# Turning V in the bank of the rows, in two halves, with a new order of calls on three engines

## The chip, the core and the metric

The kernel runs on one core of a Trainium2 chip. The metric is the device time of one execution in microseconds (us), median of several runs. Time before: 935.91 us (3 runs, 935.36 to 937.05).

## The reference

One layer of a graph network on 100,000 nodes of 64 channels with 25,000 edges sorted by their target. What is computed, cut to what matters:

```python
h = maximum(layernorm(x), 0)                       # 100000 x 64
m = h @ weight[0]
msg = concat([m[dst] * ew, m[src] * ew, (edge_attr[:, :3] @ W_e + b_e) * ew]) @ W_pre + b_pre
mean, mean_sq, mn, mx = segment sums, minima and maxima of msg over dst
std = sqrt(relu(mean_sq - mean * mean) + 1e-5)
agg = concat([mean, mn, mx, std]); amp = log(deg + 1) / avg_log
out = concat([m, agg, agg * amp, agg * amp / amp]) @ W_post + b_post
r = sigmoid(i_r + h_r); z = sigmoid(i_z + h_z); n = tanh(i_n + r * h_n)   # GRU, from out and h
return x + (1 - z) * n + z * h
```

Nearly all nodes have no edge, so `out` is for them a fixed linear function of h. The kernel computes the GRU of every node that way (the dense part), and for the last edge of each target a second result from the real sums (the edge part), which it then writes over the dense one.

## The kernel before, in words

The work goes in 25 blocks. Block b has 4096 nodes (four chunks of 1024, each a tile of 128 partitions by 512, two nodes' channels stacked over the partitions) and 1024 edges (eight tiles of 128, two halves of four tiles). The last block is half as long. There is no scheduler: each engine has its own `step(i)` in which the calls stand in an order written out by hand, and semaphores join them. In step i, `p` is the block before (its edges are being finished) and `n` the one after (its rows and edges are being started).

The dense part of one chunk c, with the engine that does it:

- ACT `scale_rows` (8 instructions, tile XN): layer norm of the rows; PE `rows_in`: four 128x128 transposes into the PSUM bank TIN; ACT `take_h`: TIN through Relu to HT.
- PE `gates`: four products of HT with DW into the four banks of GATE (0 is r, 1 is z, 2 and 3 are the two parts of n). ACT `gate_r` (tile SR), `gate_z` (in place), DVE `reset_n` (tile T, L647) and `input_n` (tile U, L656), ACT `gate_n` (tile NN), DVE `keep_old` (ZH) and `take_new` (ZN).
- PE `rows_out`: ZH and ZN turned back and summed in the bank TOUT; DVE `add_x` (L683): TOUT plus X to OUT. SP stores OUT when all four chunks are there, and then loads the next X.

The edge part of a block:

- POOL gathers the edges' rows (`gather`, L440, 16 indirect DMAs per block, two blocks ahead), and scatters results (L455, 8 per block).
- DVE `edge_stats` (L585), `centre_edges` (EC), `rstd`, `weights`, `weighted` (tile V, L631).
- PE `turn_v`: eight transposes of V into EP, a pair of PSUM banks; ACT `take_v`: EP to VTS, two halves; PE `messages`: VTS by QW plus ATT by WAUG, into EP; ACT `messages`: EP to H (copy and square).
- DVE `scan` (L699 sums in S, L702 maxima in MX), `means`; ACT `squares_of_means` (M); DVE `variances`, `variances_up`; ACT `roots` (tile MST through Sqrt, then SD, with a table load on either side).
- in the next block's step: PE `post` (16 products MST and MX by ROWP into EP), DVE `post_scaled`, `post_sum` (HO), PE `turn_ho`, ACT `take_ho` (HOT), PE `edge_gates` (two halves, into EP), ACT `edge_gates_rz` (RZ), DVE `edge_reset_n` (TG, L735), `edge_input_n` (UG, L740), ACT `edge_gate_n` (NG), DVE `edge_mix_less`, `_times`, `_plus` (DG), POOL `finish` (RES, L450: DG plus XG).
- DVE `keep_h` (L637) multiplies EC by RSTD into HO for the later mixing.

EP thus serves, in turn, V transposed, the messages, the post products, HO transposed and the edge gates. TIN serves the rows alone, four times a block. All ACT calls go through one helper and carry its line, L1061.

Of the kernel before, what the change touches and what calls it, by code (L numbers as in the profile page):

```python
# [29 lines left out]
P = 128  # L30
# [81 lines left out]
def gnn_kernel(nc, x, gidx, keys, key_b, attr_r, by_row, by_channel, biases, b_pre, deg_hist, ident, out):  # L112
# [4 lines left out]
    with ctx:  # L117
# [177 lines left out]
        def halves_of(b):  # L295
            return tiles_of(b) // TH
# [258 lines left out]
        def _(dve):  # L555
# [202 lines left out]
            def step(i, new=True, old=True):  # L758


                p, n = i.next(-1), i.next()
                reset_n(i, 0)
                input_n(i, 0)
                if old:
                    add_x(p, 3)
                keep_old(i, 0)
                take_new(i, 0)
                scan(i, 0)
                scan(i, 1)
                keep_h(i)  # L770
                reset_n(i, 1)
                if new:
                    edge_stats(n)
                input_n(i, 1)
                if new:
                    row_stats(n, 0)
                keep_old(i, 1)
                take_new(i, 1)
                if old:
                    post_scaled(p)  # L780
                if new:
                    row_stats(n, 1)
                if old:
                    post_sum(p)
                means(i)
                if new:
                    row_stats(n, 2)
                reset_n(i, 2)
                variances(i)
                input_n(i, 2)  # L790
                variances_up(i)
                if old:
                    edge_reset_n(p, 0)
                keep_old(i, 2)
                if old:
                    edge_input_n(p, 0)
                if new:
                    row_stats(n, 3)
                add_x(i, 0)
                if new:  # L800
                    centre_edges(n)
                    rstd(n)
                    shifts(n)
                take_new(i, 2)
                if new:
                    weights(n)
                if old:
                    edge_reset_n(p, 1)
                    edge_input_n(p, 1)
                add_x(i, 1)  # L810
                if new:
                    weighted(n)
                reset_n(i, 3)
                input_n(i, 3)
                keep_old(i, 3)
                if old:
                    edge_mix_less(p)
                    edge_mix_times(p)
                take_new(i, 3)
                if old:  # L820
                    edge_mix_plus(p)
                add_x(i, 2)

            def zeros():
                for to, value in ((WAUG, 0.0), (ONESB, 1.0), (SW, 0.0), (CARRY, 0.0)):
# [233 lines left out]
        def _(act):  # L1059
# [130 lines left out]
                    cols = slice(HALF * h, HALF * h + HALF)  # L1190
                    act_on(to[:, cols], of[:, cols], ACT.Copy).then_inc(copied, 1)

            def take_v(i):
                halves_out(i, VTS, q["vt_done"], q["qk_done"], q["vt_copied"], halves_of(i))

            def take_ho(b, halves=2, of=EP):
                halves_out(b, HOT, q["t3_done"], q["g_done"], q["t3_copied"], halves, of)

            def step(i, new=True, old=True):
                p, n = i.next(-1), i.next()  # L1200
                gate_n(i, 0)
                messages(i, 0)
                take_h(i, 1)
                messages(i, 1)
                scale_rows(i, 2)
                gate_z(i, 1)
                gate_r(i, 1)
                take_h(i, 2)
                gate_n(i, 1)
                scale_rows(i, 3)  # L1210
                gate_r(i, 2)
                if old:
                    take_ho(p)
                squares_of_means(i)
                gate_z(i, 2)
                take_h(i, 3)
                if old:
                    edge_gates_rz(p, 0)
                gate_n(i, 2)
                roots(i, new)  # L1220
                gate_r(i, 3)
                if old:
                    edge_gates_rz(p, 1)
                if new:
                    scale_rows(n, 0)
                gate_z(i, 3)
                if old:
                    edge_gate_n(p, 0)
                if new:
                    take_h(n, 0)  # L1230
                if old:
                    edge_gate_n(p, 1)
                gate_n(i, 3)
                if new:
                    take_v(n)
                    gate_r(n, 0)
                    scale_rows(n, 1)
                    gate_z(n, 0)

            b0, b1 = At(None, 0), At(None, 1)  # L1240
# [16 lines left out]
            first_roots(True)  # L1257
            take_h(b0, 3)
            gate_n(b0, 2)
            take_v(b0)  # L1260
            gate_r(b0, 3)
            gate_z(b0, 3)
            gate_n(b0, 3)
# [9 lines left out]
            take_h(b1, 0)  # L1273
            gate_r(b1, 0)
            gate_z(b1, 0)
            take_v(b1)
# [27 lines left out]
        def _(pe):  # L1304
# [30 lines left out]
            def counts_by_tile():  # L1335
# [3 lines left out]
                tr(EP[:, 0:half], CNT_T[:, 0, :], ID[0:half, 0:half])  # L1339
                tr(EP[:, P:P + half], CNT_T[:, 1, :], ID[0:half, 0:half]).then_inc(q["products"], 1)  # L1340

            def rows_in(i, c):
                if c >= chunks_of(i):
                    return

                pe.wait_ge(q["xn_scaled"], i.times(CHUNKS, c + 1))
                wait(pe, q["td_copied"], i.times(CHUNKS, c))
                for k in range(4):
                    g = GC * c + 2 * k
                    last = tr(TIN[:, P * k:P * k + P], XN[i.par][:, g:g + 2, :].rearrange("p g c -> p (g c)"), ID[:, :])  # L1350
                last.then_inc(q["td_done"], 1)
# [75 lines left out]
            def step(i, new=True, old=True):  # L1427
                p, n = i.next(-1), i.next()
                messages(i, 0)
                rows_in(i, 1)  # L1430
                messages(i, 1)
                gates(i, 1)
                rows_in(i, 2)
                if old:
                    post(p, i)
                gates(i, 2)
                if old:
                    turn_ho(p)
                rows_in(i, 3)
                if old:  # L1440
                    edge_gates(p, 0)
                rows_out(i, 0)
                gates(i, 3, (0, 2))
                if old:
                    edge_gates(p, 1)
                rows_out(i, 1)
                gates(i, 3, (3, 1))
                rows_out(i, 2)
                if new:
                    rows_in(n, 0)  # L1450
                    turn_v(n)
                    gates(n, 0, (0, 2))
                    gates(n, 0, (3, 1))
                rows_out(i, 3)

            b0, b1 = At(None, 0), At(None, 1)
            run_starts()
# [10 lines left out]
            rows_in(b0, 3)  # L1468
            rows_out(b0, 1)
            gates(b0, 3)  # L1470
            turn_v(b0)
            rows_out(b0, 2)
            pe.wait_ge(q["wau_loaded"], 16)
            messages(b0, 0)
# [3 lines left out]
            counts_by_tile()  # L1478
            gates(b1, 0)
            pe.wait_ge(q["counts_copied"], 1)  # L1480
            turn_v(b1)
            pe.wait_ge(q["post_weights"], 1)
            pe.wait_ge(q["bias_loaded"], 32)
            step(At(None, 1))
# [1 line left out]
                step(At(None, k))  # L1486
            def last_step(i, p):

                pe.wait_ge(q["vt_copied"], i.times(2, halves_of(i)))
# [78 lines left out]
```

## Time and profile before

| what | us |
|---|---|
| median of 3 runs | 935.91 |
| the profiled execution, its own time | 935.87 |
| its span, first to last instruction | 934.0 |
| outside the span | 1.87 |
| granted TensorE clock, mean of the span | 0.977 |
| busy: DVE, PE, ACT, POOL | 840.4, 805.1, 779.0, 659.9 |

The share of the busy time is over the whole span. The middle of the span is a repetition: one step of about 35 us for each of the blocks, with the granted clock at 1.00 (the full 2.4 GHz). Before it lie some 73 us of preparation and the first block, behind it the half block and the last scatters. In the rows further down, a start is in us from the start of the span; the time of an instruction runs to its end, so that on one engine the next may start a little (0.06 to 0.08 us) before it.

### The profile page before, as it was taken

To read this page: it belongs to the slowest core of one execution; us is meant where nothing else is said; L and a number is where in the kernel's file an instruction comes from. 1 tells how busy PE (TensorE), PEld (TensorE's weight loads), DVE (VectorE), ACT (ScalarE), POOL (GpSimd) and SP (SyncE) were. 2 spreads that over 40 slices of the span, in tenths; PEclk is the share of its full clock that TensorE was granted. 3 is DMA by queue.
4 is the path that set the end of the run, shared out by engine and by line. 5 is a ranking of instruction groups with operands and counts; after the bars stand their busy time and mean duration, and the time that the engine had idled before them with its cause. 6 is when DMAs were issued, how large, how long until landed. Compare 5 with 4: busy or idle time off the path is not lost. (4 is left out here: it accounts for less than half of the span.)

```text
span 934.0 us, 13455 instructions
## 1 busy us (share of the span) xinstructions
PE 805.1 (86%) x3753; PEld 503.3 (54%) x3801; DVE 840.4 (90%) x1694; ACT 779.0 (83%) x1618; POOL 659.9 (71%) x641
## 2 busy tenths in 40 slices
PE   3838889999999999999999999999999999999970
PEld 2424565565565565565565565565565565565650
DVE  6887999999999999999999999999999999999860
ACT  3886888988988988988988988988988988989850
POOL 7787477777777777777777777777777777762144
PEclk9969999999999999999999999999999999999995
DMA  4723254254254254254354354254254354352210
GB/s 156 193 83 120 77 188 127 90 186 127 93 188 129 92 189 128 94 190 128 97 188 129 96 188 128 100 185 129 99 186 128 100 186 128 100 183 89 101 74 25
DMA packets 46220, 121.77 MB, mean 130 GB/s; under 512 B 14790, under 2 KB 17932, under 8 KB 40130
## 3 DMA queue, kind: packets, MB, share of 16 engines
q1 hardware_dynamic: 26894, 102.01, 31.8%
q0 software_dynamic: 18816, 18.07, 8.1%
q10 hardware_dynamic: 436, 0.83, 0.2%
q8 instruction: 31, 0.51, 0.2%
q14 instruction: 43, 0.35, 0.1%
HBM read 82.24 MB, written 39.86 MB: 131 GB/s over the span
## 5 line engine op out<-in xcount | busy, mean ns | idle before, releaser
L440 POOL DMA_INDIRECT XG<-in_x,GIDX x392 | 405.7, 1035 | 120.2 <-issue 112.7
L1361 PE MATMUL GATE<-HT,DW 128*128 128x512 f32 x784 | 368.5, 608 | 17.9 <-ACT HT L1061 16.1
L1061 ACT ACTIVATE XN<-X,SHIFT,RSTD 128x64 f32<-128x64 f32 x784 | 270.2, 434 | 4.7 <-DVE SHIFT L618 4.1
L455 POOL DMA_INDIRECT out<-RES,FIRST_SIDX x196 | 211.3, 1078 | 73.0 <-issue 58.3
L1361 PEld LDWEIGHTS GATE<-HT,DW 128*128 128x128 f32 x784 | 138.7, 192 | 174.6 <-issue 97.3
L1061 ACT ACTIVATE NN<-U,DB 128x512 f32<-128x512 f32 x98 | 71.1, 726 | 66.8 <-DVE U L656 66.6
L1424 PE MATMUL EP<-SW,HOT 128*128 128x256 f32 x384 | 98.5, 379 | 1.2
L606 DVE BATCH_NORM_STATS2 STATS<-X 128x6 f32<-128x128 f32 x392 | 85.9, 285 | 6.4 <-DMA X<-in_x 6.4
L1370 PE MATMUL TOUT<-ID,ZH 128*128 128x128 f32 x392 | 60.6, 277 | 29.3 <-DVE OUT L683 29.3
L647 DVE SCALAR_TENSOR_TENSOR T<-GATE,DB,SR 128x512 f32<-128x512 f32 x98 | 73.1, 746 | 12.7 <-ACT SR L1061 11.4
L1370 PEld LDWEIGHTS TOUT<-ID,ZH 128*128 128x128 f32 x392 | 45.3, 141 | 71.5 <-issue 66.7
L1424 PEld LDWEIGHTS EP<-SW,HOT 128*128 128x128 f32 x384 | 73.2, 191 | 13.4 <-issue 0.3
L450 POOL TENSOR_TENSOR RES<-DG,XG 128x512 f32<-128x512 f32 (+1 forms) x25 | 31.1, 1246 | 69.6 <-DVE DG L756 69.6
L1061 ACT ACT_TABLE_LOAD x57 | 73.1, 1283 | 4.0 <-issue 3.1
L656 DVE TENSOR_TENSOR U<-T,GATE 128x512 f32<-128x512 f32 x98 | 67.2, 685 | 9.0 <-DVE T L647 1.0
L1401 PE MATMUL EP<-ROWP,MST 128*128 128x128 f32 x384 | 74.8, 276 | 0.0
L1402 PE MATMUL EP<-ROWP,MX 128*128 128x128 f32 x384 | 74.2, 275 | 0.0
L1061 ACT ACTIVATE GATE<-GATE,DB 128x512 f32<-128x512 f32 x98 | 63.6, 649 | 6.0 <-PE GATE L1361 5.4
L672 DVE SCALAR_TENSOR_TENSOR ZN<-GATE,NN 128x512 f32<-128x512 f32 x98 | 67.0, 684 | 1.4 <-ACT NN L1061 1.4
L699 DVE TENSOR_TENSOR_SCAN S<-SEG,S,H 128x512 f32<-128x512 f32 x48 | 61.1, 1272 | 7.5 <-ACT H L1061 7.3
L1061 ACT ACTIVATE SR<-GATE,DB 128x512 f32<-128x512 f32 x98 | 66.8, 681 | 1.2 <-PE GATE L1361 0.9
L665 DVE TENSOR_TENSOR ZH<-HT,GATE 128x512 f32<-128x512 f32 x98 | 66.5, 678 | 0.3 <-ACT GATE L1061 0.3
(193 smaller groups left out, 1350.9 us busy)
## 6 DMA issues: line engine op xcount, KB each, us to landing
SEG<-seg_rows SPq DMA_DIRECT2D x25, 1536.0 KB
out<-OUT SPq DMA_DIRECT2D x24, 1024.0 KB, 5.0
X<-in_x SPq DMA_DIRECT2D x23, 1024.0 KB
parked<-RES SPq DMA_DIRECT2D x25, 256.0 KB
XG<-in_x,GIDX POOLq DMA_INDIRECT x392
out<-RES,FIRST_SIDX POOLq DMA_INDIRECT x196
ATT<-attr_rows SPq DMA_DIRECT2D x75, 30.0 KB
X<-in_x SPq DMA_DIRECT2D x3, 512.0 KB, 8.1
```

The source lines that it names most:

```text
L440: pool.indirect_dma_start(XG[b.slot][:, t, w, :], None, x, bass.IndirectOffsetOnAxis(GIDX[:, at:at + 1], 0)).then_inc(gathered[b.slot], 16)
L455: pool.indirect_dma_start(out, bass.IndirectOffsetOnAxis(index[:, at + t:at + t + 1], 0), results[:, t, :], None, bounds_check=bound, oob_ ...
L606: last = dve.bn_stats(STATS[:, k, :, :].rearrange("p w k -> p (w k)"), X[b.par][:, 2 * k:2 * k + 2, :].rearrange("p g c -> p c g"))
L647: making("t", stt(T[:, :], GATE[:, 2, :], DB[:, 2:3], SR[c % 2][:, :], ALU.add, ALU.mult))
L656: tt(U[c % 2][:, :], T[:, :], GATE[:, 3, :], ALU.add).then_inc(q["t_u"], 1)
L672: stt(ZN[c % 2][:, :], GATE[:, 1, :], 1.0, NN[c % 2][:, :], ALU.subtract, ALU.mult, reverse0=True)\
L1061: return act.activation(out_, in_, func, **kw)
L1361: mm(GATE[:, g, :], DW[:, g, :], HT[c % 2][:, :], start=True, stop=True).then_inc(q["gates_done"], 1)
L1370: last = mm(TOUT[:, P * k:P * k + P], part[c % 2][:, P * k:P * k + P], ID[:, :], is_transpose=True, start=part is ZH and k == 0, stop=part ...
L1401: mm(to[:, t, :], sums_of(b)[:, cols], OW1[:, 0:P], start=True, stop=False)
L1402: last = mm(to[:, t, :], MX[b.par][:, cols], OW2[:, 0:P], start=False, stop=True)
L1424: last = mm(to[:, t, :], HOT[:, cols], SW[:, :], start=False, stop=t % 2 == 1, skip_group_check=True)
```

## The change

1. V is turned in TIN and no longer in EP, four tiles at a time. The second half can be turned only when ACT has copied the first out of TIN, and the next rows can be turned only when both halves are out. `take_v` and `turn_v` get a half as argument, `messages` of half h waits for half h alone, and the wait of `turn_v` for EP (for the edge gates' last reader, `gru_u`) moves to `messages`.
2. The order of the calls in `step` is another on DVE, ACT and PE. The scans are the same instructions.
3. In the first blocks and in `last_step` the calls are adapted (two halves in place of one call). SP's list is the same; POOL's differs by line numbers alone.

The core of the diff (of the reordered lists the new DVE and PE ones):

```diff
-            def take_v(i):
-                halves_out(i, VTS, q["vt_done"], q["qk_done"], q["vt_copied"], halves_of(i))
+            def take_v(i, h):
+                if h >= halves_of(i):
+                    return
+                act.wait_ge(q["vt_done"], i.times(2, h + 1))
+                wait(act, q["qk_done"], i.times(2))
+                act_on(VTS[:, HALF * h:HALF * h + HALF], TIN[:, :], ACT.Copy).then_inc(q["vt_copied"], 1)
...
+            def turned_copied():
+                if rows_turned[0]:
+                    pe.wait_ge(q["td_copied"], rows_turned[0])
+                if halves_turned[0]:
+                    pe.wait_ge(q["vt_copied"], halves_turned[0])
...
-                wait(pe, q["td_copied"], i.times(CHUNKS, c))
+                turned_copied()
+                rows_turned[0] += 1
...
-            def turn_v(i):
+            def turn_v(i, h):
+                if h >= halves_of(i):
+                    return
                 pe.wait_ge(q["norm_done"], i.times(1, 1))
-                wait(pe, q["gru_u"], i.next(-2).times(2, 2))
-                tiles_turned(V, q["vt_done"], tiles_of(i))
+                turned_copied()
+                halves_turned[0] += 1
+                for t in range(TH):
+                    last = tr(TIN[:, P * t:P * t + P], V[:, TH * h + t, :], ID[:, :])
+                last.then_inc(q["vt_done"], 1)
...
-                pe.wait_ge(q["vt_copied"], i.times(2, halves_of(i)))
+                wait(pe, q["gru_u"], i.next(-2).times(2, 2))
+                pe.wait_ge(q["vt_copied"], i.times(2, h + 1))
```

The new order of a step, in full:

```
DVE: add_x(p,3) keep_h(i) reset_n(i,0) edge_stats(n) keep_old(i,0) input_n(i,0) scan(i,0) take_new(i,0) scan(i,1)
     centre_edges(n) row_stats(n,0) keep_old(i,1) reset_n(i,1) add_x(i,0) input_n(i,1) means(i) post_scaled(p)
     take_new(i,1) post_sum(p) reset_n(i,2) variances(i) input_n(i,2) variances_up(i) row_stats(n,1..3)
     keep_old(i,2) take_new(i,2) rstd(n) weights(n) shifts(n) add_x(i,1) edge_reset_n(p,0) edge_input_n(p,0)
     reset_n(i,3) add_x(i,2) input_n(i,3) weighted(n) keep_old(i,3) edge_reset_n(p,1) edge_input_n(p,1)
     take_new(i,3) edge_mix_less(p) edge_mix_times(p) edge_mix_plus(p)
ACT: messages(i,0) messages(i,1) take_h(i,1) gate_n(i,0) scale_rows(i,2) gate_z(i,1) take_h(i,2) gate_r(i,1)
     scale_rows(i,3) gate_n(i,1) gate_r(i,2) squares_of_means(i) gate_z(i,2) take_ho(p) take_h(i,3) gate_n(i,2)
     roots(i) edge_gates_rz(p,0) gate_r(i,3) scale_rows(n,0) gate_z(i,3) edge_gates_rz(p,1) take_h(n,0)
     gate_n(i,3) edge_gate_n(p,0) edge_gate_n(p,1) gate_r(n,0) scale_rows(n,1) take_v(n,0) take_v(n,1) gate_z(n,0)
PE:  messages(i,0) messages(i,1) rows_in(i,1) gates(i,1) rows_in(i,2) rows_out(i,0) post(p) gates(i,2) turn_ho(p)
     rows_in(i,3) rows_out(i,1) edge_gates(p,0) gates(i,3) rows_out(i,2) edge_gates(p,1) rows_in(n,0)
     gates(n,0,(0,2)) turn_v(n,0) rows_out(i,3) gates(n,0,(3,1)) turn_v(n,1)
```

Three places of it as they stand on the engines. On DVE, the end of a step and the start of the next, before (DG is the edge mix, OUT the dense result, T and U the two parts of the new-state input, S and MX the scans, HO what `keep_h` writes):

```order
L745 TENSOR_TENSOR DG<-HO,NG 128x512
L750 TENSOR_TENSOR DG<-DG,RZ 128x512
L672 SCALAR_TENSOR_TENSOR ZN<-GATE,NN 128x512
L756 TENSOR_TENSOR DG<-DG,NG 128x512
L683 TENSOR_TENSOR OUT<-X,TOUT 128x512
L647 SCALAR_TENSOR_TENSOR T<-GATE,DB,SR 128x512
L656 TENSOR_TENSOR U<-T,GATE 128x512
```

and now:

```order
L745 TENSOR_TENSOR DG<-HO,NG 128x512
L750 TENSOR_TENSOR DG<-DG,RZ 128x512
L756 TENSOR_TENSOR DG<-DG,NG 128x512
L683 TENSOR_TENSOR OUT<-X,TOUT 128x512
L637 SCALAR_TENSOR_TENSOR HO<-EC,RSTD 128x8x64
L647 SCALAR_TENSOR_TENSOR T<-GATE,DB,SR 128x512
L585 BN_STATS STATS<-XG 128x6 x8
L665 TENSOR_TENSOR ZH<-HT,GATE 128x512
L656 TENSOR_TENSOR U<-T,GATE 128x512
```

The three operations on DG stand in a row, HO comes right behind the last of them and one OUT, the statistics of the gathered rows have moved from behind the scans to ahead of them, and T and U are apart. On PE, the turn of a step, before (TIN rows, EP with V turned, the gates, the last rows out, the messages):

```order
L1350 MATMUL TIN<-ID,XN 128x128 x4
L1376 MATMUL EP<-ID,V 128x128 x8
L1361 MATMUL GATE<-HT,DW 128x512 x4
L1370 MATMUL TOUT<-ID,ZH 128x128 x4
```

and now:

```order
L1360 MATMUL TIN<-ID,XN 128x128 x4
L1371 MATMUL GATE<-HT,DW 128x512 x2
L1397 MATMUL TIN<-ID,V 128x128 x4
L1380 MATMUL TOUT<-ID,ZH 128x128 x4
L1380 MATMUL TOUT<-ID,ZN 128x128 x4
L1371 MATMUL GATE<-HT,DW 128x512 x2
L1397 MATMUL TIN<-ID,V 128x128 x4
L1408 MATMUL EP<-VTS,QW 128x512
L1409 MATMUL EP<-ATT,WAUG 128x512
```

The turn of V is in two pieces, with the last rows out and two gates between them, and the messages follow the second at once. On ACT the same place, now (before, VTS came from EP ahead of SR and XN, and the two halves of H had HT between them):

```order
L1056 ACTIVATE SR<-GATE,DB 128x512
L1056 ACTIVATE XN<-X,SHIFT,RSTD 128x64 x8
L1056 ACTIVATE VTS<-TIN 128x512 x2
L1056 ACTIVATE GATE<-GATE,DB 128x512
L1056 ACTIVATE H<-EP 64x512 x4
L1056 ACTIVATE HT<-TIN 128x512
```

VTS has moved behind the scaling of eight row groups, and all of H comes ahead of the next HT.

## Rows read from the trace of the kernel before

**Rows 1.** Busy time of the engines over 19 repetitions: length, PE, PEld, DVE, ACT, POOL
```profile
148.00:813.00 665.00, 613.38 (x2889) 383.74 (x2926) 633.31 (x1254) 591.37 (x1236) 504.15 (x475) 1.00 0.43 137
```

**Rows 2.** Timeline of POOL: the finish of a block, and two gathers
```profile
148.01 1.26 POOL L450 TENSOR_TENSOR RES<-DG,XG 128x512 f32<-128x512 f32 x1 [1.20 <-DVE DG L756]
...
813.21 1.26 POOL L450 TENSOR_TENSOR RES<-DG,XG 128x512 f32<-128x512 f32 x1 [1.20 <-DVE DG L756]
...
425.83 1.13 POOL L440 DMA_INDIRECT XG<-in_x,GIDX  x1 [0.30 <-issue]
...
434.71 1.90 POOL L440 DMA_INDIRECT XG<-in_x,GIDX  x1 [0.30 <-issue]
```

**Rows 3.** Waits of DVE and ACT over the same 19 repetitions: total, times, longest
```profile
DVE MST L716 <- ACT M L1061: 8.0, 19, 0.4
DVE T L647 <- ACT SR L1061: 7.0, 19, 0.4
DVE S L699 <- ACT H L1061: 4.9, 18, 0.3
...
ACT NN L1061 <- DVE U L656: 54.2, 38, 2.5
ACT HOT L1061 <- PE EP L1376: 14.9, 19, 0.8
```

**Rows 4.** Timeline of DVE in one repetition: start, time, instruction
```profile
403.00 0.75 DVE L647 SCALAR_TENSOR_TENSOR T<-GATE,DB,SR 128x512 f32<-128x512 f32 x1 [0.37 <-ACT SR L1061]
403.66 1.65 DVE L585 BATCH_NORM_STATS2 STATS<-XG 128x6 f32<-128x128 f32 x8
...
420.85 0.42 DVE L735 TENSOR_TENSOR TG<-EP,RZ 128x256 f32<-128x256 f32 x1
421.31 0.42 DVE L740 TENSOR_TENSOR UG<-TG,EP 128x256 f32<-128x256 f32 x1
...
423.38 0.74 DVE L647 SCALAR_TENSOR_TENSOR T<-GATE,DB,SR 128x512 f32<-128x512 f32 x1
424.26 0.69 DVE L656 TENSOR_TENSOR U<-T,GATE 128x512 f32<-128x512 f32 x1
```

**Rows 5.** Timeline of ACT in the same repetition
```profile
415.59 1.28 ACT L1061 ACT_TABLE_LOAD   x1
...
419.64 0.69 ACT L1061 ACTIVATE SR<-GATE,DB 128x512 f32<-128x512 f32 x1
...
420.70 2.75 ACT L1061 ACTIVATE XN<-X,SHIFT,RSTD 128x64 f32<-128x64 f32 x8
423.36 0.64 ACT L1061 ACTIVATE GATE<-GATE,DB 128x512 f32<-128x512 f32 x1
```

**Rows 6.** Timeline of PE in the same repetition: first of 16 post products, and four gates
```profile
402.22 0.41 PE L1401 MATMUL EP<-ROWP,MST 128*128 128x128 f32 x2
...
405.82 3.60 PE L1361 MATMUL GATE<-HT,DW 128*128 128x512 f32 x8
```

**Rows 7.** Timeline ahead of the repetitions, DVE's scans and POOL beside the first
```profile
54.64 1.60 DVE L699 TENSOR_TENSOR_SCAN S<-SEG,H 128x512 f32<-128x512 f32 x1
...
57.85 1.28 DVE L699 TENSOR_TENSOR_SCAN S<-SEG,S,H 128x512 f32<-128x512 f32 x1
...
54.55 0.61 POOL L512 TENSOR_TENSOR W<-W,KLF 128x200 f32<-128x200 f32 x1
```

**Rows 8.** Busy time by stretch, as in rows 1; last two columns DMA share and GB/s
```profile
427.90:428.50 0.60, 0.60 (x2) 0.00 (x0) 0.60 (x2) 0.60 (x4) 0.34 (x1) 1.00 0.01 0
...
440.00:441.00 1.00, 1.00 (x10) 1.00 (x10) 1.00 (x4) 0.05 (x1) 0.69 (x2) 1.00 0.06 18
```

**Rows 9.** Timeline of SP's queue: the store of a block's result
```profile
430.77 0.34 SPq L377 DMA_DIRECT2D out<-OUT  x1
```

**Rows 10.** Timeline of DVE in the step of block 1: its wait for X
```profile
90.00 0.88 DVE L606 BATCH_NORM_STATS2 STATS<-X 128x6 f32<-128x128 f32 x4 [1.26 <-DMA X<-in_x]
```

More of the change, by code:

```diff
@@ L761, in step @@
                 p, n = i.next(-1), i.next()
-                reset_n(i, 0)
-                input_n(i, 0)
                 if old:
                     add_x(p, 3)
[L766 to L769, printed above, removed]
                 keep_h(i)
-                reset_n(i, 1)
+                reset_n(i, 0)
                 if new:
                     edge_stats(n)
-                input_n(i, 1)
+                keep_old(i, 0)
+                input_n(i, 0)
+                scan(i, 0)
+                take_new(i, 0)
+                scan(i, 1)
                 if new:
+                    centre_edges(n)
                     row_stats(n, 0)
                 keep_old(i, 1)
+                reset_n(i, 1)
+                add_x(i, 0)
+                input_n(i, 1)
+                means(i)
+                if old:
+                    post_scaled(p)
                 take_new(i, 1)
                 if old:
[L780 to L783, printed above, removed]
                     post_sum(p)
-                means(i)
-                if new:
-                    row_stats(n, 2)
                 reset_n(i, 2)
@@ L791, in step @@
                 variances_up(i)
+                if new:
+                    row_stats(n, 1)
+                    row_stats(n, 2)
+                    row_stats(n, 3)
+                keep_old(i, 2)
+                take_new(i, 2)
+                if new:
+                    rstd(n)
+                    weights(n)
+                    shifts(n)
+                add_x(i, 1)
                 if old:
                     edge_reset_n(p, 0)
-                keep_old(i, 2)
-                if old:
                     edge_input_n(p, 0)
+                reset_n(i, 3)
+                add_x(i, 2)
+                input_n(i, 3)
                 if new:
[L798 to L806, printed above, removed]
+                    weighted(n)
+                keep_old(i, 3)
                 if old:
@@ L809, in step @@
                     edge_input_n(p, 1)
[L810 to L815, printed above, removed]
+                take_new(i, 3)
                 if old:
@@ L818, in step @@
                     edge_mix_times(p)
-                take_new(i, 3)
-                if old:
                     edge_mix_plus(p)
-                add_x(i, 2)
             def zeros():
@@ L1200, in step @@
                 p, n = i.next(-1), i.next()
+                messages(i, 0)
+                messages(i, 1)
+                take_h(i, 1)
                 gate_n(i, 0)
-                messages(i, 0)
-                take_h(i, 1)
-                messages(i, 1)
                 scale_rows(i, 2)
                 gate_z(i, 1)
+                take_h(i, 2)
                 gate_r(i, 1)
-                take_h(i, 2)
+                scale_rows(i, 3)
                 gate_n(i, 1)
-                scale_rows(i, 3)
                 gate_r(i, 2)
+                squares_of_means(i)
+                gate_z(i, 2)
                 if old:
                     take_ho(p)
-                squares_of_means(i)
-                gate_z(i, 2)
                 take_h(i, 3)
+                gate_n(i, 2)
+                roots(i, new)
                 if old:
                     edge_gates_rz(p, 0)
-                gate_n(i, 2)
-                roots(i, new)
                 gate_r(i, 3)
-                if old:
-                    edge_gates_rz(p, 1)
                 if new:
@@ L1227, in step @@
                 if old:
-                    edge_gate_n(p, 0)
+                    edge_gates_rz(p, 1)
                 if new:
                     take_h(n, 0)
+                gate_n(i, 3)
                 if old:
+                    edge_gate_n(p, 0)
                     edge_gate_n(p, 1)
-                gate_n(i, 3)
                 if new:
-                    take_v(n)
                     gate_r(n, 0)
                     scale_rows(n, 1)
+                    take_v(n, 0)
+                    take_v(n, 1)
                     gate_z(n, 0)
@@ L1259, in _ @@
             gate_n(b0, 2)
-            take_v(b0)
+            take_v(b0, 0)
+            take_v(b0, 1)
             gate_r(b0, 3)
@@ L1275, in _ @@
             gate_z(b1, 0)
-            take_v(b1)
+            take_v(b1, 0)
+            take_v(b1, 1)
             act.wait_ge(q["post_added"], 1)
@@ L1340, in counts_by_tile @@
                 tr(EP[:, P:P + half], CNT_T[:, 1, :], ID[0:half, 0:half]).then_inc(q["products"], 1)
+            rows_turned, halves_turned = [0], [0]
+            def turned_copied():
[3 more added lines that the diff above has]
+                    pe.wait_ge(q["vt_copied"], halves_turned[0])
             def rows_in(i, c):
@@ L1429, in step @@
                 messages(i, 0)
+                messages(i, 1)
                 rows_in(i, 1)
-                messages(i, 1)
                 gates(i, 1)
                 rows_in(i, 2)
+                rows_out(i, 0)
                 if old:
@@ L1439, in step @@
                 rows_in(i, 3)
+                rows_out(i, 1)
                 if old:
                     edge_gates(p, 0)
-                rows_out(i, 0)
                 gates(i, 3, (0, 2))
+                gates(i, 3, (3, 1))
+                rows_out(i, 2)
                 if old:
                     edge_gates(p, 1)
-                rows_out(i, 1)
-                gates(i, 3, (3, 1))
-                rows_out(i, 2)
                 if new:
                     rows_in(n, 0)
-                    turn_v(n)
                     gates(n, 0, (0, 2))
+                    turn_v(n, 0)
+                rows_out(i, 3)
+                if new:
                     gates(n, 0, (3, 1))
-                rows_out(i, 3)
+                    turn_v(n, 1)
             b0, b1 = At(None, 0), At(None, 1)
@@ L1470, in _ @@
             gates(b0, 3)
-            turn_v(b0)
+            turn_v(b0, 0)
+            turn_v(b0, 1)
             rows_out(b0, 2)
@@ L1480, in _ @@
             pe.wait_ge(q["counts_copied"], 1)
-            turn_v(b1)
+            turn_v(b1, 0)
+            turn_v(b1, 1)
             pe.wait_ge(q["post_weights"], 1)
@@ L1487, in last_step @@
             def last_step(i, p):
-                pe.wait_ge(q["vt_copied"], i.times(2, halves_of(i)))
+                pe.wait_ge(q["gru_u"], i.next(-2).times(2, 2))
                 post(p, None)
```

## The prediction, made before the changed kernel was run

> **What bounds the kernel now.** I read first the busy time over the repetitions, then the waits there, then one repetition on each engine. The finish of a block on POOL recurs 19 times between 148.01 and 813.21 us [rows 2]: the period is 665.2 / 19 = 35.0 us, and it hardly varies. Per period DVE is busy 633.31 / 19 = 33.3 us, PE 32.3, ACT 31.1 [rows 1]. So DVE is nearly the bound, with PE and ACT close behind, at full clock. The waits say what is left: DVE waits for ACT at three places, (8.0 + 7.0 + 4.9) / 19 = 1.05 us a period [rows 3], for the squares M, for SR of chunk 1, and for the first H. ACT waits 54.2 + 14.9 over 19, 3.6 a period, for U and for the turned HO: its own work is 35.0 - 3.6 = 31.4. POOL waits 1.20 a period for the last DG [rows 2]: it needs 33.8, though it counts as busy for only 504.15 / 19 = 26.5, since each issue has 0.30 of untold time ahead of it. No single engine can thus be pushed under 33.7 or so, and the change can win 1.2 us a period at most.
>
> **The change, part by part.**
>
> *Work.* PE, ACT and DVE get no instruction more or less in a repetition. V's eight transposes and two copies are the same in TIN as in EP.
>
> *DVE's own need.* A T followed at once by its U costs 424.26 - 423.38 = 0.88 to the next start; with something between, 403.66 - 403.00 = 0.66 [rows 4]. Before, two of four chunks had T and U adjacent; now none: -2 x 0.22 = -0.44. An adjacent TG and UG costs 0.46 [rows 4], against 0.34 apart; one such pair before, two now: +0.12. For DG behind DG I take the same 0.12; one such pair before, two now: +0.12. So DVE needs 35.0 - 1.05 - 0.44 + 0.24, about 33.75.
>
> *The round of the engines.* I laid out one period: zero is the start of `add_x(p,3)` on DVE; every call starts when its engine is free and its inputs are there (0.05 after the producer's end), with the times from start to start that the rows show: about 0.60 for a 128x512 on DVE and ACT, 0.9 for a gate, 2.65 for eight XN, 4.05 from the first table load to behind the second [rows 5], 3.6 for `post` and for four gates [rows 6]. On ACT:
> - H starts at 3.3 and takes 2.4, HT(1) ends at 6.3. PE's gates of chunk 1 end at 10.1; ACT, done with NN and XN at 9.6, waits 0.5 for z(1).
> - HT, SR, XN, NN to 15.1. PE has done `rows_out` and `post` at 15.0 and starts the gates of chunk 2: SR(2) waits 0.9, to 16.0. M to 17.6, z(2) waits 1.0 for the fourth gate, at 18.65.
> - HOT, HT(3), NN(2) to 21.4, the roots with their two table loads to 25.4, RZ to 26.0. DVE stands at TG from 25.7: **a new wait** of 0.4 on DVE.
> - SR(3), XN, z(3), RZ, HT, NN(3) to 31.6, where DVE waits about 0.1 to 0.2 for ZN(3), then does DG three times to 34.3. NG, SR, XN to 35.3.
> - VTS half 0 to 35.9; PE turns half 1 (0.6) and ACT waits 0.7: **the price of the one bank**. VTS half 1, z(0), and H starts again at 37.7.
>
> That is a period of 37.7 - 3.3 = 34.4. ACT's sum says the same: 31.4 of work, and waits of 0.5 + 0.9 + 1.0 + 0.7 = 3.1, together 34.5. DVE's sum too: 33.75 plus 0.4 at TG, 0.15 at ZN and 0.15 for TOUT of chunk 2, 34.45. The old waits go: M is read at 18.1 and is there at 17.7, SR(1) at 12.7 and there at 11.9, H at 4.8 and there at 4.5. These margins are small, and what is late next is SD (24.1, wanted at 24.4) and RZ.
>
> *HO beside POOL's finish.* POOL's RES starts 0.1 after the last DG and takes 1.26 [rows 2]. In the new order DVE does one OUT there (from PSUM) and then HO from EC and RSTD, both in SBUF, where before only instructions with one input from PSUM stood beside RES. The one place in this trace with a DVE instruction of two SBUF inputs beside a POOL arithmetic instruction is the first scan, 1.60 us against 1.28 for a later one [rows 7]. So HO costs 0 to 0.85 more a period (from its start at 0.6 to the end of RES at 1.45). I take the whole 0.85, as the one row shows a delay; but in the layout DVE is ahead of ACT and PE at that place. Moved through it, the 0.85 delays SD by 0.3 and the end of the period by 0.1 to 0.2. The period becomes 34.5. The Trainium skill, SBUF — State Buffer, section "Who interferes with whom", states that a VectorE instruction with two SBUF inputs contends with a GpSimd instruction that reads SBUF, and that the one issued second blocks fully. By that rule the 0.85 is paid; without it the period would be the 34.4 above. The trace's one case, 0.32 us on a scan, agrees in sign.
>
> *Statistics of gathered rows, moved 8 us forward.* They now stand 1.8 us behind the last DG. The last gather issue of that block ends 1.20 before the last DG's end (425.83 + 1.13 = 426.96, and RES at 428.16) and its packets are over by 427.9 [rows 2, 8], 0.9 later. At a period of 34.5 POOL's lead shrinks from 1.20 to 0.7, the data is there 0.2 after the DG, with 1.6 to spare: cost 0.
>
> *SP's transfers.* The store of OUT and the load of X start with the last OUT of a block, which moves from 2.2 us behind the start of the old step to 0.7. Their burst is over 9.5 us after they are issued (18 GB/s from 440.0 [rows 8], the store issued at 430.8 [rows 9]). X is wanted at 11.3, the store's end at 13.4: cost 0. In block 1, where DVE waited 1.26 us for X [rows 10], the load starts 3 us sooner: -1.3.
>
> *Ends.* In the first two blocks the turn of V in one bank adds ACT's 0.6 and PE's 0.6; in block 1 H follows 0.8 to 1.2 later: +1.2. In the last step the fourth gate comes 0.5 later: +0.5.
>
> **Sum**, against the profiled execution (935.87, which is 0.04 under the median and so stands for it): 23 steps x (34.5 - 35.0) = -11.5, +1.2, -1.3, +0.5: -11.1, so **924.8 us**, 1.2% less.
>
> **The rivals.**
> - *A: as laid out*, periods of 34.2 to 34.8, 918 to 931 us. For it: three sums meet. Chance 0.54.
> - *B: the waits are smaller than laid out* and DVE's and POOL's needs (33.75 and 33.8) decide. 23 x 1.2 = 27.6 less: 908. For it: HO's delay may be nothing and several of the waits on PE are 0.5 to 1.0 and depend on each other. Against it: the one-bank round of V is certain. Chance 0.16.
> - *C: the small margins fail.* Ten handovers a period at 0.1 where I took 0.05 give 34.9 or 35.0, and nothing is won: 934 to 936. Chance 0.13, about half of it within 0.2% (1.9 us, about what a measurement of this kernel can tell from no change).
> - *D: POOL becomes the bound*, slower than before. Its issues are sometimes long for no reason of their own: 1.90 against 0.95 at 434.71, in each period, 1.13 at 425.83 [rows 2], at places that depend on what DVE does beside them. The place is `edge_stats`, now ahead of both scans: if POOL's period passes 35.0, that is 1.2 more than 33.8, every microsecond of it reaches DVE. Two more issues at 1.90 make 33.8 + 1.9 = 35.7: 23 x 0.7 = +16, 952 us. Against it: the same number of issues, and on the average over a period the same DVE work beside them. Chance 0.17.
>
> **How the numbers follow.** Faster by over 0.2%: A, B and half of C, 0.76; the same: 0.06; slower: D and a little of C, 0.18. The likeliest case gives 924.8, rounded to 925. The range goes from 909 (most of B) to 940 (C and the mild part of D).
>
> **What would show it.** Right: POOL's finishes 34.5 apart; DVE waits for RZ at TG about 0.4 a period, none for M or SR(1); ACT waits 0.7 between the two VTS and some 2.4 for PE's gates; HO lasting up to 1.5 instead of 0.69; POOL's wait for DG at 0.7. Wrong: DVE waiting for gathers at L585 or for X (D), DVE without waits (B), or ACT waiting for H's messages, so that the scans wait again (C).

## The result, and the profile after

| what | us |
|---|---|
| median of 4 runs (1002.29 to 1011.39) | 1004.69 |
| the kernel before beside it, median of 4 | 936.48 |
| ratio, with its 95% interval | 1.0747 (1.0701 to 1.0792) |
| the profiled execution, its own time | 1011.39 |
| its span | 1009.4 |
| granted clock, mean of the span | 0.935 |

The change makes the kernel 7.5% slower. The forecast was 925.0, with a range of 909 to 940.

The first look is at the waits of the changed kernel over 730 us of its repetitions, from 150 to 880 us (total, times, longest), which answer to [rows 3]:

```profile
DVE STATS L585 <- DMA XG<-in_x,GIDX: 67.5, 9, 8.8
...
POOL RES L450 <- DVE DG L756: 51.7, 9, 7.3
...
ACT GATE L1056 <- PE GATE L1371: 42.3, 38, 2.2
...
ACT VTS L1056 <- PE TIN L1397: 15.4, 19, 0.8
...
DVE MST L711 <- PE EP L1418: 7.8, 16, 1.2
```

DVE waits 9 times, in every second block, for a gather. The page's costliest groups give it over the whole span (busy, mean ns of one, then idle before and its releaser): 88.7 us, which is more than the 75.5 by which this execution is longer than the one of before.

```profile
L585 DVE BATCH_NORM_STATS2 STATS<-XG 128x6 f32<-128x128 f32 x196 | 40.6, 278 | 88.7 <-DMA XG<-in_x,GIDX 88.7
```

**One such place, on three engines.** DVE's timeline (start, time, instruction, idle before it):

```profile
267.48 0.68 DVE L683 TENSOR_TENSOR OUT<-X,TOUT 128x512 f32<-128x512 f32 x1
268.08 0.68 DVE L637 SCALAR_TENSOR_TENSOR HO<-EC,RSTD 128x512 f32<-128x512 f32 x1
268.68 0.75 DVE L647 SCALAR_TENSOR_TENSOR T<-GATE,DB,SR 128x512 f32<-128x512 f32 x1
278.21 1.66 DVE L585 BATCH_NORM_STATS2 STATS<-XG 128x6 f32<-128x128 f32 x8 [8.78 <-DMA XG<-in_x,GIDX]
...
311.21 0.68 DVE L683 TENSOR_TENSOR OUT<-X,TOUT 128x512 f32<-128x512 f32 x1
311.81 1.38 DVE L637 SCALAR_TENSOR_TENSOR HO<-EC,RSTD 128x512 f32<-128x512 f32 x1
...
345.98 0.68 DVE L683 TENSOR_TENSOR OUT<-X,TOUT 128x512 f32<-128x512 f32 x1
```

SP's queue issues the store of OUT and the load of X as soon as that OUT is done:

```profile
268.19 0.35 SPq L377 DMA_DIRECT2D out<-OUT  x1
268.58 0.43 SPq L352 DMA_DIRECT2D X<-in_x  x1
```

POOL's timeline has its block finishes, to be read against [rows 2], with the last gather of the block ahead of them:

```profile
232.89 1.27 POOL L450 TENSOR_TENSOR RES<-DG,XG 128x512 f32<-128x512 f32 x1 [6.04 <-DVE DG L756]
...
268.69 0.95 POOL L440 DMA_INDIRECT XG<-in_x,GIDX  x1 [0.30 <-issue]
269.66 1.28 POOL L450 TENSOR_TENSOR RES<-DG,XG 128x512 f32<-128x512 f32 x1
...
303.11 0.94 POOL L440 DMA_INDIRECT XG<-in_x,GIDX  x1 [0.30 <-issue]
311.38 1.26 POOL L450 TENSOR_TENSOR RES<-DG,XG 128x512 f32<-128x512 f32 x1 [7.33 <-DVE DG L756]
...
348.16 1.27 POOL L450 TENSOR_TENSOR RES<-DG,XG 128x512 f32<-128x512 f32 x1
```

What is to be seen:
- Where POOL waited for nothing between two finishes, they lie 269.66 - 232.89 = 36.77 and 348.16 - 311.38 = 36.78 apart. It needed 33.8 before. So it is two microseconds behind the period in which DVE works, 345.98 - 311.21 = 34.77.
- Being late, it issues the last gather at 268.69, behind the store and the load. DVE wants it at 269.4 and gets it at 278.21.
- That wait of 8.8 gives POOL time to catch up: POOL needs only 311.38 - 7.33 - 269.66 = 34.4 for this block, as DVE stands still in part of it; the next last gather is issued at 303.11, the finish then waits 7.33 for DVE, and the block after starts with both side by side. In it POOL falls 2 behind again. Hence every second block.

The busy time by stretch shows how long the burst lasts (last three columns: granted clock, DMA share, GB/s):

```profile
268.00:269.00 1.00, 1.00 (x3) 0.19 (x1) 1.00 (x3) 1.00 (x3) 0.69 (x2) 1.00 0.00 0
269.00:270.00 1.00, 0.89 (x6) 0.69 (x6) 0.43 (x1) 0.19 (x2) 0.97 (x2) 1.00 0.99 385
270.00:271.00 1.00, 1.00 (x4) 0.48 (x3) 0.00 (x0) 1.00 (x2) 0.94 (x1) 1.00 1.11 426
271.00:272.00 1.00, 1.00 (x5) 0.35 (x4) 0.00 (x0) 0.99 (x3) 0.79 (x1) 1.00 0.97 238
272.00:273.00 1.00, 0.48 (x5) 0.24 (x3) 0.00 (x0) 0.96 (x3) 0.69 (x2) 1.00 0.93 246
273.00:274.00 1.00, 0.00 (x0) 0.00 (x0) 0.00 (x0) 0.97 (x2) 0.69 (x2) 1.00 1.00 360
274.00:275.00 1.00, 0.90 (x2) 0.30 (x2) 0.00 (x0) 0.04 (x1) 0.70 (x2) 1.00 0.99 377
275.00:276.00 1.00, 0.22 (x1) 0.00 (x0) 0.00 (x0) 0.00 (x0) 0.92 (x1) 1.00 0.92 336
276.00:277.00 1.00, 0.00 (x0) 0.00 (x0) 0.00 (x0) 0.00 (x0) 0.77 (x1) 0.80 0.84 266
277.00:278.00 1.00, 0.00 (x0) 0.00 (x0) 0.00 (x0) 0.00 (x0) 0.69 (x2) 0.50 0.23 49
```

The 2 MB of store and load fill the DMA engines from 269 to 277, and the gather, issued 0.5 behind the store and 0.1 behind the load, is there about 1 us after they thin out. The same gather landed 0.9 after its issue when the queues were empty [rows 2, 8]. The Trainium skill, DMA: Bandwidth & Descriptors, section "Queues, rings and completion order", says that a transfer's completion signal goes out on each DMA engine only behind every earlier write of that engine, whichever queue it came from; the 8.6 us from the end of this issue (269.64) to 278.21 agree. No run here separates this ordering from a plain sharing of the DMA engines with the 2 MB.

The last columns also show a second loss: with PE idle the granted clock goes to 0.80 and then 0.50 (1.2 GHz). Over 730 us of the repetitions it is 0.95 in the mean, where it was 1.00 [rows 1].

**Why POOL needs 3 us more.** It issues the same 16 gathers and 8 scatters. Between the finishes at 393.16 and 428.16 of before, the 24 issues take 25.25 in sum; between 311.38 and 348.16 here they take 28.19. The difference of 2.9 accounts for the 3.0 of its need. The sum splits into issues of 0.94 to 1.02 and nine that are longer; before, seven were. Three of the nine, and then the DVE instruction that each of them overlaps:

```profile
316.83 1.73 POOL L440 DMA_INDIRECT XG<-in_x,GIDX  x1 [0.30 <-issue]
...
326.66 1.91 POOL L440 DMA_INDIRECT XG<-in_x,GIDX  x1 [0.30 <-issue]
...
340.59 1.99 POOL L440 DMA_INDIRECT XG<-in_x,GIDX  x1 [0.30 <-issue]
```

```profile
316.54 1.27 DVE L699 TENSOR_TENSOR_SCAN S<-SEG,S,H 128x512 f32<-128x512 f32 x1
...
326.52 1.23 DVE L711 TENSOR_TENSOR MST<-S,SEG 128x1024 f32<-128x1024 f32 x1 [0.24 <-PE EP L1418]
...
340.53 1.22 DVE L631 SCALAR_TENSOR_TENSOR V<-EC,RW 128x1024 f32<-128x1024 f32 x1
```

Each issue starts while DVE is in an instruction with both inputs in SBUF, and ends about 0.8 behind it (318.56 and 317.81, 328.57 and 327.75, 342.58 and 341.75): nearly its own 0.94 after DVE is through. The 1.90 of [rows 2] at 434.71 is of the same kind: a scan of S stands beside it at 434.59. An issue that begins beside an MX scan, which reads EP in PSUM, is not longer. The pattern holds beyond these rows: of the changed kernel's issues from 150 to 860 us, 95 began inside a DVE instruction with two SBUF inputs and at least 0.1 before its end, and each ended 0.74 to 0.87 behind it; 306 began elsewhere and took 0.94 to 1.07. The other 42 began within 0.1 of the start of such an instruction: about 2 us if it was EC, with one exception not longer if it was another. The number of long issues is thus set by where the two orders meet.

### The profile page after: what moved, and what is told of

Read it like the earlier page. It is cut to its first block and busy times, and to the rows that moved or that the text cites. A ratio compares the mean times of both kernels' runs of the same rounds, so it can differ in the third digit from the quotient of the medians.

```text
span 1009.4 us, 13531 instructions
## 1 busy us (share of the span) xinstructions
PE 828.3 (82%) x3801; PEld 520.5 (52%) x3801; DVE 849.4 (84%) x1694; ACT 784.5 (78%) x1618; POOL 700.0 (69%) x641
## 5 line engine op out<-in xcount | busy, mean ns | idle before, releaser
L440 POOL DMA_INDIRECT XG<-in_x,GIDX x392 | 443.6, 1132 | 120.6 <-issue 112.0
L1371 PE MATMUL GATE<-HT,DW 128*128 128x512 f32 x784 | 401.4, 646 | 115.8 <-ACT HT L1056 62.6
L1371 PEld LDWEIGHTS GATE<-HT,DW 128*128 128x128 f32 x784 | 147.2, 203 | 288.2 <-issue 105.9
L585 DVE BATCH_NORM_STATS2 STATS<-XG 128x6 f32<-128x128 f32 x196 | 40.6, 278 | 88.7 <-DMA XG<-in_x,GIDX 88.7
L606 DVE BATCH_NORM_STATS2 STATS<-X 128x6 f32<-128x128 f32 x392 | 81.5, 280 | 6.1 <-DMA X<-in_x 5.4
L683 DVE TENSOR_TENSOR OUT<-X,TOUT 128x512 f32<-128x512 f32 x98 | 66.3, 676 | 0.0
```

What stands on the lines that cost most here:

```text
L440: pool.indirect_dma_start(XG[b.slot][:, t, w, :], None, x, bass.IndirectOffsetOnAxis(GIDX[:, at:at + 1], 0)).then_inc(gathered[b.slot], 16)
L606: last = dve.bn_stats(STATS[:, k, :, :].rearrange("p w k -> p (w k)"), X[b.par][:, 2 * k:2 * k + 2, :].rearrange("p g c -> p c g"))
L683: tt(OUT[:, groups, :].rearrange("p g c -> p (g c)"), X[i.par][:, groups, :].rearrange("p g c -> p (g c)"), TOUT[:, :], ALU.add).then_inc( ...
L1371: mm(GATE[:, g, :], DW[:, g, :], HT[c % 2][:, :], start=True, stop=True).then_inc(q["gates_done"], 1)
```

## The experiments

Four theories. **G**: the gathers come late, as POOL is too slow and then stands behind the burst. **T**: the turn of V in one bank makes the round longer. **P**: HO beside RES is the loss. **L**: once the gathers are cured, HO and RES hold each other up and set the period. The kernel before took 936.07 to 936.40 (medians) on the chips of these runs. Only the part of each edit that matters is shown; `...` marks what is left out.

**1. The statistics back behind the scans** (the rest of the change stays)

```diff
                 reset_n(i, 0)
-                if new:
-                    edge_stats(n)
                 keep_old(i, 0)
...
                 scan(i, 1)
                 if new:
+                    edge_stats(n)
                     centre_edges(n)
```

> The changed kernel with one call moved on DVE: the statistics of the gathered rows stand behind both scans again, about 8 us later in the step. Theory G (gathers): the loss is DVE's wait for gathered rows that land late, 88.7 us in all in the changed kernel's profile. Then the waits at L585 nearly vanish, and the time is 1004.7 - 80 or so, 920 to 930; if POOL itself needs more than 35 us a period (36.8 in some periods of the changed kernel) it becomes the bound, up to 965. Theory T (the one bank for V) and theory O (the new order of PE and ACT is slow by itself): no wait of theirs changes, time stays at 995 to 1005.

Measured: 949.66, ratio 1.0136 (1.0112 to 1.0161). No wait for a gather is left. POOL's finishes are 35.69 apart, with a wait in each; the one wait of DVE in the repetitions is a new one:

```profile
433.25 1.27 POOL L450 TENSOR_TENSOR RES<-DG,XG 128x512 f32<-128x512 f32 x1 [2.17 <-DVE DG L756]
...
468.94 1.26 POOL L450 TENSOR_TENSOR RES<-DG,XG 128x512 f32<-128x512 f32 x1 [2.18 <-DVE DG L756]
```

```profile
DVE ZH L665 <- ACT GATE L1055: 19.8, 20, 1.0
```

POOL needs 35.69 - 2.18 = 33.5 again: the 3 us came with the place of one call on DVE. But the early statistics had covered z(0), which now stands behind both VTS: 1.0 a period, so moving them is no cure.

**2. The bank alone**: V in TIN in halves, with the calls in the order of before

```diff
-                    take_v(n)
+                    take_v(n, 0)
                     gate_r(n, 0)
                     scale_rows(n, 1)
+                    take_v(n, 1)
...
-                    turn_v(n)
                     gates(n, 0, (0, 2))
+                    turn_v(n, 0)
                     gates(n, 0, (3, 1))
+                    turn_v(n, 1)
```

> The old order of the calls with V turned in the bank of the rows in halves: on PE the first half stands between the two pairs of gates, the second behind them, on ACT the copies stand ahead of SR and behind the eight XN; all other calls as in the kernel before. Theory G: the bank alone costs what its round puts on ACT and PE, 0 to 1 us a period, 936 to 958, and no wait for gathered rows. Theory T: most of the loss is here, 980 or more.

Measured: 972.58, ratio 1.038 (1.0356 to 1.0403), above what was expected. Its period is 442.40 - 405.68 = 36.7. The waits:

```profile
ACT VTS L1061 <- PE TIN L1403: 30.2, 19, 1.6
```

```profile
DVE ZH L665 <- ACT GATE L1061: 21.8, 19, 1.2
```

In an order that was not made for it, the one bank costs 1.7 a period.

**3. The order alone**: the new lists of calls, with V turned whole in EP

```diff
-                    take_v(n, 0)
-                    take_v(n, 1)
+                    take_v(n)
...
-                    turn_v(n, 0)
+                    turn_v(n)
                     rows_out(i, 3)
                     gates(n, 0, (3, 1))
-                    turn_v(n, 1)
```

> The new order of the calls with V turned whole in EP, as before. Theory G: the statistics of the gathered rows stand early here too, so DVE waits for gathers as in the changed kernel, 990 to 1010. Theory T: without the one bank the loss is gone, 915 to 936.

Measured: 1011.38 (1005.31 to 1013.26), ratio 1.0799 (1.0771 to 1.0827). The loss is all there without the bank, so T does not explain it. Waits over the whole span:

```profile
DVE STATS L585 <- DMA XG<-in_x,GIDX: 79.0, 11, 8.0
```

**4. The gathers ahead of the scatters on POOL**

```diff
                     gather(i.next(2), 0)
+                    gather(i.next(2), 1)
...
                     scatter(i.next(-2))
-                if more:
-                    gather(i.next(2), 1)
```

> The changed kernel with POOL's list alone changed: all 16 gathers of a block stand ahead of the 8 scatters, so the last gather is issued some 10 us earlier. Theory G: DVE's waits at L585 are gone, POOL may lag behind without holding DVE, periods of 34.8, time 918 to 930. If POOL needs 36.8 a period throughout and this reaches the end, up to 960. Theories T and O: no change, 995 to 1010.

Measured: 946.71 (939.43 to 947.57, 8 runs), ratio 1.0093 (1.0069 to 1.0117). One wait for a gather is left, 13.71 in block 1. The period is 35.15. Neither POOL nor DVE waits for anything in the repetitions, and DVE's HO is the longest seen:

```profile
401.23 2.20 DVE L636 SCALAR_TENSOR_TENSOR HO<-EC,RSTD 128x512 f32<-128x512 f32 x1
```

```profile
401.58 1.28 POOL L450 TENSOR_TENSOR RES<-DG,XG 128x512 f32<-128x512 f32 x1
...
436.72 1.29 POOL L450 TENSOR_TENSOR RES<-DG,XG 128x512 f32<-128x512 f32 x1
```

With the late gathers out of the way, 58 of the 68 us are back.

**5. The same edit on the kernel before**, as a control

> Control: the kernel before with POOL's 16 gathers ahead of the 8 scatters. There the gathered rows are wanted 8 us later and never waited for, and POOL waits 1.2 us a period. Both theories: 934 to 940; a shift comes only from other meetings of POOL's issues with DVE.

Measured: 936.33, ratio 1.0001 (0.9992 to 1.0011). By itself the edit is worth nothing.

**6. Five scatters of eight**

```diff
-                rows_to_out(FIRST_SIDX, TILES * b.off, RES[b.par], scattered[b.par], tiles)
+                rows_to_out(FIRST_SIDX, TILES * b.off, RES[b.par], scattered[b.par], tiles if final else 5)
```

The counts in the waits for the scatters are lowered to match. This kernel leaves out part of the result: the rows of three tiles in eight keep their dense value.

> The changed kernel with POOL relieved of work: of the eight scatters of a block's results only five are issued (the rows of three tiles in eight keep their dense result; leaves out part of the output). DVE, ACT and PE have the same lists. Theory G: POOL needs some 4 us less a period, its last gather is issued ahead of SP's burst, the waits of 7 to 9 us at L585 vanish, the periods are 34.8 and only the wait of 13.8 in block 1 stays: 1009.4 - 88.7 + 13.8 gives a span of 934, time 930 to 940. Rival P (POOL's lateness matters, but through HO beside RES and not through the gathers): 945 or more.

Measured: 932.37 (925.77 to 933.38, 10 runs), ratio 0.9945 (0.9925 to 0.9965). POOL has room:

```profile
391.31 1.26 POOL L450 TENSOR_TENSOR RES<-DG,XG 128x512 f32<-128x512 f32 x1 [3.46 <-DVE DG L756]
...
426.08 1.26 POOL L450 TENSOR_TENSOR RES<-DG,XG 128x512 f32<-128x512 f32 x1 [3.46 <-DVE DG L756]
```

The period is 34.77, the round of the other engines as it comes without POOL. HO still takes 1.39 here, so P falls: that cost is within a period of 34.8. Three runs took 926 and the others 931 to 933. The profiled one (925.77) waits 5.91 for the gather in block 1, where the changed kernel waits 13.76; that the slower runs waited longer there is likely, but no trace of them shows it.

**7. The burst behind the gathers**: SP waits for the gathers that DVE wants next, then stores and loads

```diff
                 sp.wait_ge(q["out_done"], i.times(CHUNKS, chunks_of(i)))
+                if i.off >= 1 and i.off + 2 < BLOCKS:
+                    g = i.next(2)
+                    sp.wait_ge(gathered[g.slot], g.turn(16 * 2 * TILES) - 16 * 2 * (TILES - tiles_of(g)))
```

> The changed kernel with one wait on SP: the store of a block's result, and with it the load of the next X, is issued only when the gathers that DVE wants next have landed. Theory G in its second part (a gather issued behind the burst of store and load lands only with it, some 8 us later, where alone it lands in 1): the waits at L585 shrink to what POOL itself is late, 0 to 3 us a block, and time falls to 945 to 970, POOL's own need (35 to 36.8 a period) then setting the pace. If the gathers' landing does not hang on the burst, the waits stay and the time is 1000 or more.

Measured: 949.96 (946.34 to 955.66), ratio 1.0133 (1.0099 to 1.0167). POOL is as late as in the changed kernel, but the gather is alone:

```profile
440.97 0.94 POOL L443 DMA_INDIRECT XG<-in_x,GIDX  x1 [0.30 <-issue]
```

```profile
443.42 1.67 DVE L588 BATCH_NORM_STATS2 STATS<-XG 128x6 f32<-128x128 f32 x8 [1.71 <-DMA XG<-in_x,GIDX]
```

```profile
443.46 0.34 SPq L380 DMA_DIRECT2D out<-OUT  x1
```

It is there 443.42 - 441.91 = 1.5 after its issue ended, against 8.6 behind the burst. The burst is thus what turns POOL's small lateness into 7 to 9 us. What is left is the lateness itself: DVE waits for gathers 18 times, 30.9 us in all, and POOL's finishes are 35.5 apart.

**8. HO later**: the kernel of experiment 4 with `keep_h` behind the second scan

```diff
-                keep_h(i)
                 reset_n(i, 0)
...
                 scan(i, 1)
+                keep_h(i)
```

> The kernel with all gathers ahead of the scatters, and HO moved from right behind the last DG (where it ran beside POOL's RES and took 2.20 us against 0.68) to behind both scans. Theory L (HO and RES hold each other up, as both read two tiles from SBUF): HO takes 0.68 again, the period falls from 35.15 to what ACT and PE allow, 34.3 to 34.6, or to POOL's need if that is larger; span 944.7 - 22 x 0.7, time 925 to 935. Rival (POOL's need of 35.15 is the bound of itself and HO's length only its sign): DVE waits elsewhere, 943 to 948.

Measured: 938.13 (932.43 to 939.34, 10 runs), ratio 1.0013 (0.9999 to 1.0028). The time lies between what the two theories expected. The period falls from 35.15 to 34.70, by 0.45 where HO got 1.5 shorter. POOL waits for nothing in either kernel, and the sum of its 24 issues falls by as much as the period: from 26.55 (from the finish at 401.58 in experiment 4) to 26.09 (from 392.83 to 427.54 here). So POOL's own need gives both periods, and the place of HO changes it by changing what the issues meet. That HO's length set the period of 35.15, as L says, is not shown: HO lasts longer the later RES comes, and so can be the sign of a late POOL. DVE, which had no wait in experiment 4, has one here:

```profile
392.83 1.31 POOL L450 TENSOR_TENSOR RES<-DG,XG 128x512 f32<-128x512 f32 x1
...
427.54 1.29 POOL L450 TENSOR_TENSOR RES<-DG,XG 128x512 f32<-128x512 f32 x1
```

```profile
395.53 0.69 DVE L664 TENSOR_TENSOR ZH<-HT,GATE 128x512 f32<-128x512 f32 x1 [0.72 <-ACT GATE L1055]
```

**9. The first block too**: as 8, with the statistics behind the scans in the step of block 1 alone

```diff
-                if new:
+                if new and i.off > 1:
                     edge_stats(n)
...
                 keep_h(i)
+                if new and i.off == 1:
+                    edge_stats(n)
```

> The kernel with the gathers first and HO late, and the statistics of the gathered rows behind the scans in the step of block 1 alone, where the early place cost a wait of 7.1 (in other executions 13.8) for the gathers. Theory G: that wait is gone, the periods stay at 34.7, time 938.1 - 7 to - 14: 924 to 931, faster than the kernel before by about 1%. If other waits of the first block take its place: 932 to 938.

Measured: 932.30 (931.53 to 932.97), ratio 0.9954 (0.9941 to 0.9967). It is 0.5% faster than the kernel before, less than G expected: the wait for the gather in block 1 shrinks to 0.54, but the scan ahead of it now waits 3.64 for H.

**10. U ahead of ZH**: as 9, with the two calls of chunk 0 exchanged, so that z(0) is wanted 0.6 later

```diff
-                keep_old(i, 0)
                 input_n(i, 0)
+                keep_old(i, 0)
```

> As the one before, with keep_old(i,0) behind input_n(i,0) in place of ahead of it. DVE waited 0.72 a period there for ACT's z(0), which the one bank for V puts behind both VTS. If that wait is part of what sets the period: 34.1 to 34.4, time 7 to 14 less than the kernel without this swap. If POOL's need (34.7 without any wait for DVE) sets it: no difference within 2 us, and the wait turns up elsewhere on DVE.

Measured: 931.70, ratio 0.9949 (0.9937 to 0.9962), the same as 9 within the intervals. The wait for z(0) is gone but for one of 0.9, and the scan waits for H in its place, while POOL's finishes stay 34.7 apart. So DVE had room, and POOL's need is the bound:

```profile
DVE S L698 <- ACT H L1057: 9.0, 21, 0.4
```

**11. The cures without the bank**: V turned whole in EP (as in 3), with the edits of 4, 8 and 9

> The same cures (gathers first, HO late, statistics late in block 1) on the new order with V turned whole in EP: what the one bank itself is worth in the new order. Theory T2 (the bank's round costs ACT 0.8 a period and puts z(0) late): faster than with the bank, 910 to 925. Theory N (V's turn in EP must wait for the last reader of EP, the second UG, and so holds PE): slower than with the bank, 935 to 960.

Measured: 931.35 (930.57 to 934.71, 6 runs), ratio 0.9956 (0.9939 to 0.9972). This lies outside both ranges expected. With POOL setting the pace (period 34.74) the one bank is worth nothing either way; what it would be worth without that bound is not shown.

## Why the prediction was wrong

- **The step that failed is "Statistics of gathered rows, moved 8 us forward: cost 0".** It took POOL's need as a fixed 33.8, so that a period of 34.5 left a lead of 0.7, and it took 0.9 from the last issue to its data. Both were readings of before that the change itself moves. The need became 36.8, since more issues fell beside DVE instructions with two inputs in SBUF, and the data came 8.6 after the issue's end in place of 0.9, since the late gather stood behind SP's 2 MB. The step on SP's transfers asked only whether X and the store were in time, not what stands behind them: the store moved 1.5 us forward in the block and so closed in on the gather. Experiments 4, 6 and 7 each take one link of this away, and experiment 1 two at once (how early the gather is wanted, and POOL's longer need); each brings back 55 to 72 us. Experiment 3 shows that it is the order's doing.
- **Rival D named the place and was too small.** It said that POOL might pass the period, that the long issues depend on what DVE does beside them, and that `edge_stats` would wait. What was held against it failed: with the same number of issues and the same DVE work, the 24 issues took 28.19 and not 25.25, since the meetings changed and not the work. And it priced POOL's lateness microsecond for microsecond, 952. The burst made 7 to 9 of each 2.
- **The round of the engines held.** An undisturbed period is 34.77 against 34.5 laid out. The wait between the two VTS is 15.4 / 19 = 0.81 against 0.7, and ACT's waits for PE's gates in the period from 311 are 0.53, 0.27 and 1.08 against 0.5, 0.9 and 1.0. The wait of DVE for RZ (0.4) did not come; one of 0.24 for the post products did. The DVE waits of [rows 3] are gone. With POOL given room, experiment 6 ran at 925.8 to 933.4 where 924.8 was summed.
- **DVE's own need** was put at 33.75, without HO's delay. The period of 34.77 has 0.24 of waits and 0.7 of HO, which leaves 33.8.
- **HO beside POOL's finish** took 1.38 against 0.68, 0.70 of the 0.85 allowed, and by experiment 6 it fits in a 34.77 period.
- **The ends.** Block 1 was to gain 1.3. The wait for X there did go, and one of 13.76 for the gather stands in its place: the same failed step.
- **The bound of 1.2 a period** was not passed: the best versions run at 34.7, 0.3 under the 35.0 of before.

What stays open: why POOL and DVE settle on the same 34.70 in experiments 8 to 10. That an issue is held by the DVE instruction beside it is read from the rows, where the pattern has few exceptions; no experiment shifts one against the other by itself. Why an issue that begins within 0.1 of the start of EC is held, and beside V or the second MST most often not, is open. Open too is what decides whether block 1 waits 6 to 7 or 14 us for its gather.

## What to carry to other kernels

A margin read from a trace holds for the meeting of two orders in that trace. When a consumer moves forward, ask how long the producer's engine works if it meets other instructions, and what transfers will then stand ahead of its last one; being 2 us late cost 9 here. When a reordering gives far less than laid out, look first for a period that alternates between two lengths: it tells of an engine that cannot keep up and is let catch up by a stall. A cover has to be looked for as well: the early statistics hid z(0), and removing them alone traded one wait for another.

## What was not expected of the hardware

- A POOL indirect DMA issue of 0.94 to 0.98 us took 1.05 to 2.13 when it began beside a DVE instruction with two SBUF inputs (a sum scan, V, MST, EC, HO, DG): it ended 0.74 to 0.87 behind that instruction. It kept its length beside one with an input from PSUM. Over a block that was 25.25 us before and 28.19 after.
- HO waited for RES whichever of the two started first, in the two cases read. At 401.23 it began 0.35 ahead of RES and took 2.20, at 311.81 it began 0.43 behind and took 1.38; both times it ended 0.55 to 0.57 behind RES, which kept its 1.26 to 1.28. The Trainium skill, SBUF — State Buffer, section "Who interferes with whom", says that such a pair contends, and the trace agrees; it also says that the order of issue decides who blocks, and at 401.23, where HO began first, it did not.
- A 1 MB store and a 1 MB load, at 238 to 426 GB/s, held a gather of one tile back by 7 us: it was there 8.6 after its issue ended, against 1.5 in experiment 7. Its issue began 0.1 behind the load's.
- While PE stood idle in the wait, the granted clock fell to 0.80 and then to 0.50, and it was still 0.50 when DVE went on at 278.21.
